# Cross-attention stage: work dealt by head, first two stacks kept within SBUF, maxima negated from PSUM, router for four batches

### What is the reference?

```python
# x, ctx: [16, 128, 256]; 8 heads split the 128 rows, 16 rows each
xn = layernorm(x)                                   # over the 256
qk = einsum('bdm,bdn->bmn', heads(xn), heads(ctx)) / sqrt(16)   # 256 x 256 per head
x  = x + einsum('bmn,bcn->bcm', softmax(qk), heads(ctx))
# routed layer: each of 16 experts takes the 128 rows (of all 2048) with its highest probability
S  = softmax(layernorm(x) @ router_w + router_b)    # [2048, 16]
x  = x + sum over the experts that took a row of S * (layernorm(x) @ expert_w + expert_b)
x  = x + masked_attention(layernorm(x), ctx)
x  = x + topk_ffn(layernorm(x))                     # half of 512 rows, gelu
```

### Which lines change?

The parts get two buffers of six slots, so that copies of the high and middle parts fill a whole stack in SBUF. The first two pairs are moved from SBUF to SBUF, one transfer per head, the first pair with a signal per two heads; later pairs go by device memory as before. The maxima are transposed unsplit in f32, and negated and split from PSUM by ScalarE and VectorE. Router logits are computed for four batches at once, transposed, for twelve of the sixteen batches. Constants and masks are made in the last two batches. Many late buffers are laid over others. The pieces of work are interleaved with single heads on all engines.

```diff
-        q_parts = sb("q_parts", [P, 3, 2 * D], BF16)
+        q_parts = sb("q_parts", [P, 2, 6, 2 * D], BF16)
-        k_parts = sb("k_parts", [P, 3, 2 * D], BF16)
+        k_parts = sb("k_parts", [P, 2, 6, 2 * D], BF16)
...
+        DIRECT = 2
+        K_SLOTS, Q_SLOTS = (0, 3, 5), (0, 1, 2)
...
+        def load_query(eng, h, u):
+            eng.dma_start(q_stack[0:QROWS, u % SLOTS, h].rearrange("p b n -> p (b n)"),
+                          q_parts[h * C:(h + 1) * C, u % 2]).then_inc(head_signal(u, h), 16)
...
             def load_stacks(u):
                 slot = u % SLOTS
-                wait_apart(sp, s["parts_written"], 96 * (u + 1))
-                if u > 0:
-                    wait_apart(sp, s["stacks_loaded"], 96 * u)
+                wait_apart(sp, s["parts_written"], 96 * (u - DIRECT + 1))
                 if u >= SLOTS:
                     wait_apart(sp, s["scorest_ready"], STEPS * (u - SLOTS + 1))
...
+                for h in heads:
+                    sp.dma_start(k_stack[0:QROWS, u % SLOTS, h].rearrange("p b n -> p (b n)"),
+                                 k_parts[h * C:(h + 1) * C, u % 2]).then_inc(head_signal(u, h), 16)
...
-            write_k_parts(0)
-            write_q_parts(0)
-            load_stacks(0)
-            write_k_parts(1)
-            write_q_parts(1)
+            load_keys(0, range(0, 8))
+            load_queries(0, range(4, 8))
+            load_keys(1, range(0, 8))
             load_in(2)
-            load_stacks(1)
+            load_queries(1, range(0, 5))
+            load_neg_rows(0)
+            load_queries(1, range(5, 8))
             load_in(3)
-            load_neg_rows(0)
...
             def high_k(u):
-                if u > 0:
-                    act.wait_ge(s["parts_written"], 96 * u)
-                act.wait_ge(in_loaded[u], 32)
+                if u > 1:
+                    wait_parts_read(act, u - 2)
+                wait_ctx(act, u)
...
-            def negate(b):
-                i = b % 2
-                if b > 1:
-                    dve.wait_ge(s["max_t"], b - 1)
-                dve.wait_ge(s["max_done"], NH * (b + 1))
-                dve.tensor_scalar(neg_parts[:, i, :, 0, :], row_max[:, i, :, :], -1.0, None, ALU.mult).then_inc(s["neg_high"], 1)
+            def low_neg(b):
                 dve.wait_ge(s["neg_high"], b + 1)
-                dve.scalar_tensor_tensor(neg_parts[:, i, :, 1, :], row_max[:, i, :, :], -1.0, neg_parts[:, i, :, 0, :],
-                                         ALU.mult, ALU.subtract).then_inc(s["neg_parts"], 1)
+                dve.scalar_tensor_tensor(neg_rows[:, b % 2, 1, :], small_bank[0:NH, 0:D], -1.0, neg_rows[:, b % 2, 0, :],
+                                         ALU.mult, ALU.subtract).then_inc(s["neg_copied"], 1)
...
-            def copy_neg(b):
+            def high_neg(b):
                 act.wait_ge(s["max_t"], b + 1)
                 if b > 1:
                     act.wait_ge(neg_loaded[b % 2], 32 * (b // 2))
-                act.copy(neg_rows[:, b % 2, :], small_bank[0:2 * NH, 0:P].bitcast(BF16)).then_inc(s["neg_copied"], 1)
+                act.activation(neg_rows[:, b % 2, 0, :], small_bank[0:NH, 0:D], ACT.Copy, scale=-1.0).then_inc(s["neg_high"], 1)
...
+            def router_of_four(g):
+                if g == 0:
+                    pe.wait_ge(s["w_router"], 16 * 5)
+                pe.wait_ge(s["xnt_copied"], 4 * g + 4)
+                pe.wait_ge(s["x1_done"], 4 * g + 5)
+                for k in range(2):
+                    for i in range(4):
+                        ins = pe.matmul(rows_bank[i * Q:(i + 1) * Q, D:D + P], wr_moving[:, k, D - NE:D + NE], xnt_all[:, 4 * g + i, k, :],
+                                        start=(k == 0), stop=(k == 1))
+                ins.then_inc(s["lgt_ready"], 1)
...
                 both(0)
+                if p > 2:
+                    xn_t(p - 3)
                 both(1)
                 if p + 1 < NB:
                     max_t(p + 1)
                 if p > 1:
                     turn_back(p - 2)
                 both(2)
-                if p > 2:
-                    router(p - 3)
+                if p > 0:
+                    values_half(p - 1, 1, 0)
                 both(3)
                 if p > 0:
-                    values_of_four(p - 1, 1)
+                    values_half(p - 1, 1, 1)
                 both(4)
+                if p in (7, 11, 15):
+                    turn_logits((p - 7) // 4)
+                if p % 2 == 1 and (p + 1) // 2 < NU:
+                    ctx_t((p + 1) // 2)
+                if p in (6, 10, 14):
+                    router_of_four((p - 6) // 4)
                 both(5)
                 if p > 0:
                     turn_values(p - 1)
                 both(6)
-                if p % 2 == 0 and p // 2 + 1 < NU:
-                    ctx_t(p // 2 + 1)
+                values_half(p, 0, 0)
                 both(7)
-                if p > 1:
-                    xn_t(p - 2)
-                values_of_four(p, 0)
+                values_half(p, 0, 1)
```

More of the change, by code:

```diff
@@ L190, in build_program @@
         neg_loaded = [sem("s_neg_loaded0"), sem("s_neg_loaded1")]
+        first_loaded = [sem("s_first_loaded%d" % g) for g in range(NH // 2)]
+        slot_loaded = [sem("s_slot_loaded%d" % i) for i in range(SLOTS)]
+        x_loaded = sem("s_x_loaded")
         in_loaded = [sem("s_in_loaded%d" % u) for u in range(NU)]
@@ L199, in is_n, with head_signal, wait_unit, wait_parts_read @@
             return isinstance(u, int) and u == n
+        DIRECT = 2
+        K_SLOTS, Q_SLOTS = (0, 3, 5), (0, 1, 2)
+        def head_signal(u, h):
+            return first_loaded[h // 2] if u == 0 else slot_loaded[u % SLOTS]
+        def wait_unit(eng, u):
+            if u == 0:
+                for semaphore in first_loaded:
+                    eng.wait_ge(semaphore, 64)
+            else:
+                direct = 32 * NH if u % SLOTS == 1 else 0
+                eng.wait_ge(slot_loaded[u % SLOTS], direct + 96 * (u // SLOTS + (1 if u % SLOTS == 2 else 0)))
+        def wait_parts_read(eng, u):
+            if u < DIRECT:
+                wait_unit(eng, u)
+            else:
+                eng.wait_ge(s["parts_written"], 96 * (u - DIRECT + 1))
+        def wait_x(eng, u):
+            if u == 0:
+                eng.wait_ge(x_loaded, 16)
+            else:
+                eng.wait_ge(in_loaded[u], 32)
+        def wait_ctx(eng, u):
+            eng.wait_ge(in_loaded[u], 16 if u == 0 else 32)
+        def load_query(eng, h, u):
+            eng.dma_start(q_stack[0:QROWS, u % SLOTS, h].rearrange("p b n -> p (b n)"),
+                          q_parts[h * C:(h + 1) * C, u % 2]).then_inc(head_signal(u, h), 16)
         def wait_apart(eng, semaphore, value):
@@ L239, in load_stacks, with load_keys, load_queries @@
                 for first, rows in ((0, 3 * C), (3 * C, 2 * C), (5 * C, C)):
-                    sp.dma_start(k_to[first:first + rows], k_rows[3 * C - rows:3 * C]).then_inc(s["stacks_loaded"], 16)
-                    sp.dma_start(q_to[first:first + rows], q_rows[0:rows]).then_inc(s["stacks_loaded"], 16)
+                    sp.dma_start(k_to[first:first + rows], k_rows[3 * C - rows:3 * C]).then_inc(slot_loaded[slot], 16)
+                    sp.dma_start(q_to[first:first + rows], q_rows[0:rows]).then_inc(slot_loaded[slot], 16)
+            def load_keys(u, heads):
+                if heads[0] == 0:
+                    wait_apart(sp, s["k_split"], u + 1)
+                    wait_apart(sp, s["k_copied"], 2 * u + 2)
+                for h in heads:
+                    sp.dma_start(k_stack[0:QROWS, u % SLOTS, h].rearrange("p b n -> p (b n)"),
+                                 k_parts[h * C:(h + 1) * C, u % 2]).then_inc(head_signal(u, h), 16)
+            def load_queries(u, heads):
+                if u > 0 and heads[0] == 0 or u == 0:
+                    wait_apart(sp, s["q_split"], u + 1)
+                    wait_apart(sp, s["q_copied"], 2 * u + 2)
+                for h in heads:
+                    load_query(sp, h, u)
             def load_neg_rows(b):
@@ L367, in _ @@
             root_q(0)
+            wait_apart(pool, s["q_split"], 1)
+            rest_k(1)
+            low_k(1)
             root_q(1)
+            rest_q(1)
+            low_q(1)
+            pool.memset(values[:, NB // 2:NB, :, :, C:2 * C].rearrange("p b k h c -> p (b k h) c"), 1.0).then_inc(s["values_ones"], 1)
             rest_k(2)
@@ L510, in maximum @@
                 step = NH * b + h
+                if b > 1 and h == 0:
+                    dve.wait_ge(s["max_t"], b - 1)
                 dve.wait_ge(s["scores_ready"], step + 1)
@@ L558, in _, with take_four_logits @@
-            for p in range(NB + 3):
-                if p + 2 < NB:
-                    for h in range(4):
-                        maximum(p + 2, h)
-                if 0 <= p - 2 < NB:
-                    add_x1(p - 2)
-                if 0 <= p - 3 < NB:
```

(155 more changed lines are left out.)

251 lines of the change are left out of this document (141 added, 110 removed).

### What does the profiler show before the change?

The page is one execution under the profiler, slowest core; times in us unless marked ns, Lnnn a source line. Parts: engine busy times, 40 slices in busy tenths (PEclk is TensorE's granted clock), DMA queues, the critical chain, the costliest instruction groups (busy, mean ns, idle before and its releaser), DMA issues.

```text
span 387.6 us, 6934 instructions
## 1 busy us (share of the span) xinstructions
PE 284.1 (73%) x2032; PEld 193.6 (50%) x2032; DVE 273.2 (70%) x895; ACT 168.4 (43%) x389; POOL 127.0 (33%) x210
## 2 busy tenths in 40 slices
PE   1007498698698788999899344405599999999995
PEld 0001154355355455656457121103378888888884
DVE  7419568678789897888423889883678887888531
ACT  3301257566466376767752100001125545654531
POOL 3003434574728465222334301011322334133200
PEclk9999999789989699999999655555559999999999
DMA  4498668766859374720033000000000000000001
GB/s 113 128 187 178 135 143 169 150 159 144 196 127 165 103 139 89 155 36 3 2 113 105 2 1 0 0 1 0 0 1 3 27 2 27 27 27 1 27 27 54
DMA packets 19741, 28.73 MB, mean 74 GB/s; under 512 B 3538, under 2 KB 17794, under 8 KB 18178
## 3 DMA queue, kind: packets, MB, share of 16 engines
q1 hardware_dynamic: 19714, 28.40, 32.2%
HBM read 19.82 MB, written 8.39 MB: 73 GB/s over the span
## 4 chain that ended last, share of the span: by engine, by line
PE 31%; DVE 25%; issue 13%; POOL 12%; DMA 6%; ACT 5%; SPq 5%; DVEq 1%; POOLq 1%; ACTq 0%
PE pv_bank L979 4%; DMA q_parts_dram<-q_parts 4%; POOL rstd L343 3%; PE score_bank L951 3%; PE scoret_bank L963 3%; POOL xn L361 3%; PE rows_bank L1222 3%; DMA xs<-in_x_dram 2%; PE score_bank L1203 2%; PE turned_bank L1140 2%; SPq L225 2%; POOL var_eps L341 2%; PE pv_bank L1140 2%; DVE junk L601 2%; DVE row_max L512 2%
## 5 line engine op out<-in xcount | busy, mean ns | idle before, releaser
L512 DVE TENSOR_REDUCE row_max<-score_bank 128x2 f32<-128x512 f32 x128 | 83.3, 686 | 32.4 <-PE score_bank L951 30.2
L792 ACT ACTIVATE probs<-scoret_bank 128x512 f32<-128x512 f32 x128 | 72.9, 597 | 41.9 <-PE scoret_bank L963 40.8
L951 PE MATMUL score_bank<-k_stack,q_stack 96*128 96x256 bf16 x256 | 56.5, 309 | 36.3 <-DMA q_stack<-q_parts_dram 25.5
L963 PE MATMUL scoret_bank<-q_stack,k_stack 98*128 98x256 bf16 x256 | 52.6, 291 | 4.2 <-DMA q_stack<-neg_rows 2.2
L951 PEld LDWEIGHTS score_bank<-k_stack,q_stack 96*128 96x128 bf16 x256 | 21.4, 107 | 62.0 <-DVE row_max L512 25.9
L979 PE MATMUL pv_bank<-probs,values 128*32 128x256 f32 x512 | 37.3, 413 | 0.0
L341 POOL TENSOR_SCALAR var_eps<-mv 128x1 f32<-128x1 f32 x48 | 9.1, 190 | 82.3 <-DVE mv L544 39.0
L963 PEld LDWEIGHTS scoret_bank<-q_stack,k_stack 98*128 98x128 bf16 x256 | 25.2, 104 | 13.1 <-ACT probs L792 5.2
L343 POOL TENSOR_TENSOR rstd<-var_eps,minus_half 128x1 f32<-128x1 f32 x48 | 26.5, 553 | 9.1 <-POOL var_eps L341 9.1
L1222 PE MATMUL rows_bank<-k_stack,probs 128*128 128x256 f32 x128 | 29.4, 383 | 0.0
L1222 PEld LDWEIGHTS rows_bank<-k_stack,probs 128*128 128x128 f32 x128 | 23.7, 191 | 2.9
(11 more groups left out here) (189 smaller groups left out, 603.5 us busy)
## 6 DMA issues: line engine op xcount, KB each, us to landing
k_parts_dram<-k_parts SPq DMA_DIRECT2D x24, 128.0 KB
q_parts_dram<-q_parts SPq DMA_DIRECT2D x24, 128.0 KB
k_stack<-k_parts_dram SPq DMA_DIRECT2D x8, 384.0 KB, 4.9
q_stack<-q_parts_dram SPq DMA_DIRECT2D x8, 384.0 KB, 6.8
ctx<-in_ctx_dram SPq DMA_DIRECT2D x8, 256.0 KB, 3.6
xs<-in_x_dram SPq DMA_DIRECT2D x8, 256.0 KB, 4.4
k_stack<-k_parts_dram SPq DMA_DIRECT2D x8, 256.0 KB, 7.5
q_stack<-q_parts_dram SPq DMA_DIRECT2D x8, 256.0 KB, 8.5
```

Of the source, the lines that this page charges most:

```text
L512: dve.tensor_reduce(row_max[:, b % 2, :, h], score_bank[step % 2][:, :].rearrange("p (m n) -> p m n", m=2), AX.X, ALU.max).then_inc(s["max ...
L792: act.activation(probs[:, t % 8, :], scoret_bank[t % 2][:, :], ACT.Exp).then_inc(s["exp_done"], 1)
L951: ins = pe.matmul(score_bank[step % 2][:, m * D:(m + 1) * D], q_stack[0:QROWS, slot, h, i, m * P:(m + 1) * P], k_stack[0:QROWS, slot, h, i ...
L963: ins = pe.matmul(scoret_bank[t % 2][:, k * D:(k + 1) * D], k_stack[0:SROWS, slot, h, i, k * P:(k + 1) * P], q_stack[0:SROWS, slot, h, i, ...
```

### What were the times without the change?

| | before |
|---|---|
| device time, median of 3 (lowest to highest) | 396.15 us (389.9 to 399.03) |
| profiled execution: its own time, its span | 389.52 us, 387.6 us |
| TensorE busy | 284.1 us, 73% |
| VectorE busy | 273.2 us, 70% |
| ScalarE busy | 168.4 us, 43% |
| GpSimd busy | 127.0 us, 33% |
| DMA | 19,741 packets, 28.73 MB |
| granted TensorE clock, mean | 0.881 |
| row maxima, one head (L512) | 686 ns, 128 times |
| exponential, one head (L792) | 597 ns, 128 times |

### Faster or slower?

The kernel now needs 3.8% less time.

The changed kernel takes 375.57 us (median of 4 runs, 372.94 to 376.31) against 393.02 us for the kernel before (389.88 to 399.03); the ratio is 0.9621, with a 95% interval of 0.9536 to 0.9705. Two of the four runs of before (396.15 and 399.03 us) were slow ones, so the ratio compares the two others, 389.9 us on average, with the changed kernel's 375.1 us: 14.8 us, where the medians stand 17.45 us apart. The profiled execution took 374.92 us with a span of 373.1 us, against 389.52 and 387.6 us: spans 14.5 us apart.

A forecast was written before the change was run, and what follows sets the result against it. The prediction took the front of the attention stage, then the supply of operand stacks, to bound the kernel. Its terms, 10.5 + 18 + 2.5 + 1 = 32 us off 396.15, gave 364 us, between 350 and 381.

The forecast's parts named there:

- Two buffers: Attention pairs while stacks are fetched: ScalarE no longer waits for one pair's write before splitting the next; 3.6 us each, 18 us.
- The start: Front of the attention stage: first pair goes SBUF to SBUF, first scores at 18 instead of 28.6 us, 10 to 11 us earlier.
- the floor of a pair: Pairs while stacks are fetched: DMA engines busy 16.7 of 22.4 us; 18.2 us taken, with SyncE waiting for writes to land.
- The last batches: Batches after the last stack is in: perhaps 8.2 instead of 8.57 us each, 0.35 us for each of seven, 2.5 us.
- The search: Stage after attention: said to stay as it is, like the last layers, so no gain was counted.
- the masks and constants: Mask and constant work moves to where VectorE has no maxima: 1 us.

### Why the prediction had the direction and the range, and twice the gain

The kernel went from 393.02 to 375.57 us by the medians and from 389.9 to 375.1 us, 14.8 us less, by the runs that the ratio 0.9621 [0.9536, 0.9705] compares. The main cause is the earlier start: the first two pairs of batches no longer make the round through device memory. With that round alone put back, the changed kernel took 384.87 us, 9.3 us more. The second cause was not forecast at all: GpSimd's additions of the expert bias no longer hold VectorE's small operations. With the additions alone put back as before, it took 381.96 us, 6.4 us more. Two buffers for the parts bring about 2.0 us (377.6 us with the old wait alone put back from the fifth pair on, a difference inside the intervals). These three medians add up to 17.7 us, 3 us more than the 14.8 us. By the ratios to the kernel before, measured beside each, the three are worth 8.8, 4.8 and 0.7 us, 14.3 us together, so the sum holds only within the noise of single differences.

**The start, forecast as 10 to 11 us.** Right in mechanism and nearly in size: 9.3 us by the medians. The first exponential moved from 46.9 to 35.2 us, of which 9.7 us went back with the round through memory. The first scores came at 15.2 us where 18 was forecast, 13.4 us earlier than before, but the first exponential came only 11.6 us earlier. TensorE waited again, 1.55 us, for the second pair's queries, the last of the 28 transfers of single heads that SyncE issues one after the other.

**Two buffers, forecast as 3.6 us for each of five pairs, 18 us.** This step failed, and nearly all of the error is in it. It took the floor of a pair from the DMA engines (16.7 us busy in a pair, so 18.2 us with SyncE's waits) and did not ask which engine waits in order for what, once the write no longer holds ScalarE. From 60 to 145 us, with the old wait put back, ScalarE stood 12.1 us waiting for writes and 1.5 us waiting for GpSimd's scaled queries; with two buffers it stood 8.8 us waiting for the latter. Its exponentials stand behind that wait in the same queue, and TensorE behind the exponentials. With ScalarE's copies of the queries moved one or two exponentials later this wait was gone, and the kernel took 371.35 us, 4.2 us less (with intervals that overlap). A pair took 18.9 us on average from batch 3 to batch 11 there, and 19.9 us in the changed kernel.

Undisturbed pairs of that kernel took 18.1 to 18.3 us, just what the forecast had put, but that is luck in the reason: the DMA engines were busy 0.80, 0.83 and 0.54 of them, 9.8 to 15.2 us and not 16.7, and TensorE 16.0 to 16.8 us. And most of what the later copies won shows as clock: of 4.1 us between batches 3 and 11, TensorE's idle time gave 1.1 us, and its busy time for the same work 3.0 us, at a mean granted clock of 0.98 instead of 0.94. In the changed kernel, too, a pair with a mean granted clock of 0.92 took 20.2 us and one at 1.00 18.9 us. Spells at half clock thus came less often without the wait; that the wait brings them on is not shown, since this is one profiled execution of each kernel.

The granted clock in short stretches was 1.00 or 0.50, which are the levels of 2.4 and 1.2 GHz. One spell at half clock began at about 58 us, within TensorE's wait for the third pair's stack (54.7 to 59.3 us); the spells in the later pairs cannot each be tied to a wait. The Trainium skill says in "TensorE: Matmul & The Clock Gate", section "What's actually happening", that the gate is not a boost but a throttle that activity releases. The trace agrees so far that this spell began while TensorE was idle.

**The third pair, on which the forecast said nothing.** Batch 1 was 11.8 us earlier and batch 2 only 4.4. The third pair's inputs were still issued at about 23 us, behind the transfers of single heads, and its queries were split only between the first exponentials. The kernel before had the slack to hide this, the faster start had not. Prepared earlier, it brought the kernel to 373.42 us; 2.9 us were won at batch 2, 1.8 stayed. That edit also delayed the first exponential by 2.7 us, so what the wait costs by itself stays open.

**The last batches, forecast at 8.2 us instead of 8.57.** Missed: they took 8.6 us. The step read VectorE's freed time as time of the path, although the kernel before had TensorE busy 18.69 us and VectorE only 16.12 us from 160 to 180 us. With 16 matmul instructions of the values product left out, in one run, two steps at full clock (from batch 4 to 5 and from 8 to 9) took 7.4 us instead of 8.6, with the same number of VectorE's operations. For the last batches themselves, disturbed in that run, the same is argued from TensorE's load, 16.90 of 17.20 us. By this argument the order of the pieces and the negation from PSUM moved work off an engine that did not set the pace.

**The search, forecast to stay.** Missed by 5 to 6 us, on the kernel's side. In the kernel before a VectorE operation of 0.15 us took 1.18 us when GpSimd's addition (1.26 us) ran beside it, and the two ended together:

```profile
221.92 1.26 POOL L397 TENSOR_TENSOR q_stack<-q_stack,eb_rows 128x512 f32<-128x512 f32 x1 [5.24 <-ACT q_stack L849]
...
222.03 1.18 DVE L605 TENSOR_TENSOR thr<-thr,taken 128x1 int32<-128x1 int32 x1
```

The change makes additions half as long (0.72 us) and releases each by a step of the search at which VectorE does other work; from the search's first comparison to the copy of the gates it went from 44.1 to 40.5 us. With the additions put back as they were, that stretch took 44.1 us again, and the one from the last exponential to the search 19.7 us instead of 18.0. The change itself has this wait on the search's signal; the forecast passed over it. The Trainium skill, in "SBUF — State Buffer", section "Who interferes with whom", has a VectorE instruction with two SBUF inputs contend with a GpSimd instruction that reads SBUF, the later one waiting until the other is through. The traces agree: with the additions put back the small operation, issued 0.1 us behind the addition, ended at 214.79 us, the addition at 214.77.

**The sum.** 10.5 + 18 + 2.5 + 1 = 32 us was forecast. Measured, by the medians, are 9.3 + 2.0 + 0 and, unforeseen, 6.4; the 1 us for the masks and constants was not tested by itself. The forecast took its 32 us from a median of 396.15 us; from 389.9 us the same terms give 358 us. That the time fell within the range is luck: with the additions put back, so without the gain that was not forecast, the median was 381.96 us, and the range ended at 381.

### What carries over to other kernels?

When a wait is taken away, look in each engine's queue for the next wait in order before pricing the gain: here a wait of 12.1 us went and one of 8.8 us came in its place, and moving two instructions of the waiting engine won 4.2 us more. An engine's free time has no price in a stage that another engine fills (here TensorE, busy 16.90 of 17.20 us). And read the small operations of a serial stage for durations far above their usual one: a neighbour's long instruction can be the cause, and halving and pacing it gave about 5 to 6 us.

### What did the runs show of the hardware?

At the start a copy of VectorE's took six times its usual time beside GpSimd. In the changed kernel one source line copies the high query parts of a pair, 1024 bf16 columns to every second slot. For the first pair it took 0.42 us, at 9.54 us, with GpSimd idle; for the second 2.55 us, while GpSimd's subtraction and its memset ran from 21.05 to 23.94 us. A copy of the same size to adjacent slots took 0.54 us, at 12.18 us, while GpSimd ran a subtraction from 11.28 to 12.44 us. Timeline of the changed kernel:

```profile
9.54 0.42 DVE L526 COPY q_parts<-q_parts 128x1024 bf16<-128x1024 bf16 x1
...
21.05 1.15 POOL L384 TENSOR_TENSOR q_parts<-q_rest,q_parts 128x512 bf16<-128x512 f32 x1 [0.83 <-ACT q_parts L941]
...
21.68 2.55 DVE L526 COPY q_parts<-q_parts 128x1024 bf16<-128x1024 bf16 x1
...
22.14 1.80 POOL L422 MEMSET values<- 128x2048 f32 x1
```

The long copy ended 0.29 us behind the memset (24.23 against 23.94 us). No run takes the memset or the subtraction away, so that the whole difference is GpSimd's is likely and not shown.
